# Decayed-neighbour layer: the weight matrix applied to the aggregated rows, and x normalised by column blocks

## The chip, the cores and the metric

The kernel runs on one core of a Trainium2 chip. The metric is device time in microseconds of one launch; the program is written in Bass, with every engine's instructions and semaphores placed by hand.

## The reference

`x` is 4096 x 64 in float32, `adj` is 4096 x 4096 with ones at about one place in a thousand.

```python
h = jnp.maximum(_layernorm(x, axis=-1), 0.0)
support = h @ weight
mask = (adj != 0).astype(support.dtype)
rank = jnp.cumsum(mask, axis=1)
deg = rank[:, -1:]
k = jnp.minimum(deg, float(MAX_NEIGH))          # MAX_NEIGH = 100
pos = rank - (deg - k)
w = mask * jnp.where(pos > 0, DECAY ** (k - pos), 0.0)   # DECAY = 0.5
x = x + (w @ support + bias)
```

So each row of `adj` gives its neighbours weights that halve from one to the next, counted from the right end, and the last 100 neighbours count. The 67 MB of `adj` are the bulk of what is read.

## The kernel before

**Tiling.** The 4096 rows of `adj` form four row blocks ("supers") of 8 tiles of 128 rows. The columns are cut from the right end into 32 column blocks of 127 and a last one of 32 (`BC = 127`, `TAIL = 32`, `ALL = 33`): one partition of the 128 is kept for the carry between blocks. Two streams (`st` 0 and 1) of row blocks run side by side, each over `STEPS = 66` steps (two row blocks of 33 column blocks). Stream 1 starts `DELAY` steps later. One step of one stream is an *entry*; `ENTRIES` lists all 132 in order, and with the delay of 2 entry 38 is step 20 of stream 0.

**An entry.** TensorE transposes 8 tiles of 128 x 128 (L612; read as the upper halves of the float32 words) into `tr_ps`. VectorE turns them into a 0/1 mask (L448). TensorE counts neighbours by a product with a matrix of -1 and +128 (L629), in two halves `g` of 512 rows each. ScalarE turns the counts into weights with an exponential (L380, `encode`). VectorE takes the count of row 0 out of the exponent's bits and puts it in as carry of the next column block (L466; L462 in two halves where a stream runs alone). Each half's weights are multiplied with `sp`, the support of that column block (L644). `sp` holds 64 columns of the support in float32r and 64 of what float32r leaves off, so the product gives 128 rows: high and low part. Products lag by some steps (`LAGS`, `FROM`, `FLUSH`, `DEFER` make the list `MADE`).

**Order of TensorE.** In the usual entry: count half 0, products of half 0, transposes of tiles 0 to 3, count half 1, products of half 1, transposes of tiles 4 to 7 (L693 to L699). From step `NEAR` on, transposes run two steps ahead. A single `tr_ps` for each stream means that the next transposes of a stream wait for its last mask.

**Support.** `x` is loaded by row blocks (L259, L368), summed and centred by VectorE (L471, L493), squared by ScalarE (L387), scaled by GpSimd (L315, L319), transposed by TensorE (L574), rectified by ScalarE into `h_t` (L398), multiplied by the weight in 66 products of 64 columns (L587, L590), and copied as high and low part into `sp` (L405, L481). This runs in four sets during entries 0 to 15. Since `h_t` has columns of `x`'s rows on its free axis, a column block of 127 at any offset is a slice of it. GpSimd later adds the bias to `x_sb`.

**End of a row block.** ScalarE copies the accumulator (L420), TensorE transposes it back with `ident` (`turn`, L653), VectorE adds high part (L517) and low part (L519) to `x_sb`, and the result is stored. The next row block's first product of that stream waits for this (L640).

**Transfers.** SP issues all of `adj` in chunks of 4 column blocks (32 chunks, four buffers; the first four chunks in nine smaller pieces), each later chunk when the buffer's old one has been transposed (L283). Chunk 0, 2, 4 and so on belong to stream 0.

Of the kernel before, what the change touches and what calls it, by code (L numbers as in the profile page):

```python
# [7 lines left out]
P = 128  # L8
MAX_NEIGH = 100
EPS = 1e-5  # L10


def decayed_neighbour_layer(nc, x, adj, weight, bias, out):

# [18 lines left out]
    ACT = mybir.ActivationFunctionType  # L33
# [44 lines left out]
    assert TAIL == 32 and LB == 8 and SETS == 4  # L78
# [17 lines left out]
    with ctx:  # L96
# [8 lines left out]
        mask_tail = sb("mask_tail", [P, BR], BF16)  # L105
# [3 lines left out]
        xc = sb("xc", [P, 3, TILES, D], F32)  # L109
        scratch = sb("scratch", [P, 2, GR], F32)  # L110
        h_t = sb("h_t", [2 * D, 2, ROWS + TAIL], F32)
        stat = sb("stat", [P, 4, SETS, TILES], F32)
        power = sb("power", [P, TILES], F32)
        w_raw = sb("w_raw", [2 * D, D], F32)
        w_sb = sb("w_sb", [2 * D, D], F32)
        bias_sb = sb("bias_sb", [P, D], F32)
        ident = sb("ident", [P, P], F32)
# [5 lines left out]
        no_carry = sb("no_carry", [P, 1], F32)  # L123
# [6 lines left out]
        ht_zeroed = sem("ht_zeroed")  # L130
# [3 lines left out]
        fine_landed = [sem(f"fine_landed{i}") for i in range(2 * BUFS + 1)]  # L134
# [7 lines left out]
        ident_ready = sem("ident_ready")  # L142
        offset_ready = sem("offset_ready")
        no_carry_ready = sem("no_carry_ready")
        warm_ready = sem("warm_ready")
        cnt_tail_ready = sem("cnt_tail_ready")
        w_ready = sem("w_ready")
        x_summed = sem("x_summed")
        centred = [sem(f"centred{e}") for e in range(SETS)]
        squared = sem("squared")  # L150
        sq_summed = sem("sq_summed")
        root_ready = sem("root_ready")
        scaled = [sem(f"scaled{e}") for e in range(SETS)]
# [579 lines left out]
```

## Time and profile before

| | us |
|---|---|
| median of 3 runs | 228.22 |
| lowest, highest | 225.65, 228.54 |
| the profiled execution | 227.54 |
| its span | 225.8 |
| TensorE, VectorE, ScalarE, GpSimd busy | 210.5, 190.3, 193.1, 28.5 |
| DMA: 69.68 MB at a mean of | 309 GB/s |

How to read it: the span runs from the first to the last instruction of the profiled execution. Busy time counts where at least one instruction of an engine was running; instructions of one engine overlap at their edges, so a busy share near 100% doesn't by itself say that an engine can't go faster. L612 is line 612 of the kernel. A releaser ("<-") is what ended an engine's idle time.

### The profile page before, as it was taken

What the parts mean: (1) busy time and instruction counts of PE and PEld (TensorE: products, weight loads), DVE (VectorE), ACT (ScalarE), POOL (GpSimd) and SP (SyncE); (2) the same over time, 40 slices, a digit from 0 to 9 for tenths busy, and PEclk for the clock granted to TensorE, in tenths of its full rate; (3) what the DMA queues carried; (4) which work ended last, traced back from release to release, by engine and by line L of the source; (5) the groups of instructions that cost most, each with busy time, mean ns of one, the idle gap of its engine ahead of it and who ended that gap; (6) DMA issues with size and microseconds to landing.
All of it is one profiled execution on the core that took longest, in us unless ns stands there. A gap on an engine that the chain in (4) does not pass through costs nothing.

```text
span 225.8 us, 4533 instructions
## 1 busy us (share of the span) xinstructions
PE 210.5 (93%) x1722; PEld 132.5 (59%) x1722; DVE 190.3 (84%) x307; ACT 193.1 (85%) x289; POOL 28.5 (13%) x64
## 2 busy tenths in 40 slices
PE   6669889889999999999998999989999999999993
PEld 2355577666666666666655666556666666665552
DVE  7657968889999999999988799898999999999555
ACT  2446968889999999999999799979999999999860
POOL 5634558900000000000000000000000000000000
PEclk9988999999999999999999999999999999999999
DMA  7999999999799999999879699949999999900002
GB/s 191 344 352 352 346 377 386 377 355 354 277 389 347 387 361 391 368 391 376 287 286 361 233 394 387 383 173 350 388 389 384 389 384 392 335 7 0 3 0 94
DMA packets 40101, 69.68 MB, mean 309 GB/s; under 512 B 2064, under 2 KB 35088, under 8 KB 40080
## 3 DMA queue, kind: packets, MB, share of 16 engines
q1 hardware_dynamic: 39632, 68.96, 85.4%
q10 hardware_dynamic: 448, 0.43, 0.8%
q8 instruction: 14, 0.23, 0.4%
q14 instruction: 7, 0.06, 0.1%
HBM read 68.34 MB, written 1.05 MB: 307 GB/s over the span
## 4 chain that ended last, share of the span: by engine, by line
PE 77%; ACT 8%; DVE 7%; DMA 4%; SPq 2%; issue 1%; DVEq 0%
PE tr_ps L612 26%; PE acc_ps L644 24%; PE cnt_ps L629 22%; ACT wts L380 6%; DMA adj_sb<-in_adj 4%; PE acc_ps L587 3%; DVE mask_t L448 2%; DVE mask_t L466 2%; PE acc_ps L666 1%; DVE x_sb L517 1%; SPq L259 1%; SPq L248 1%; DVE x_sb L519 1%; ACT scratch L420 1%; PE acc_ps L653 1%
## 5 line engine op out<-in xcount | busy, mean ns | idle before, releaser
L380 ACT ACTIVATE wts<-cnt_ps,offset 128x512 fp32r<-128x512 f32 x264 | 179.8, 688 | 19.2 <-PE cnt_ps L629 15.6
L644 PE MATMUL acc_ps<-wts,sp 128*128 128x512 f32 x264 | 143.4, 560 | 1.5 <-DVE x_sb L519 1.5
L612 PE MATMUL tr_ps<-ident_h,adj_sb 128*128 128x128 bf16 x1056 | 103.5, 222 | 3.3 <-DVE mask_t L448 1.7
L612 PEld LDWEIGHTS tr_ps<-ident_h,adj_sb 128*128 128x128 bf16 x1056 | 62.3, 99 | 69.6 <-issue 42.4
L466 DVE TENSOR_SCALAR mask_t<-wts 1x1024 bf16<-1x1024 int32 x122 | 84.1, 690 | 21.2 <-ACT wts L380 12.6
L629 PE MATMUL cnt_ps<-mask_t,cnt_rest 128*128 128x512 bf16 x248 | 93.7, 380 | 3.3 <-DVE mask_t L466 1.2
L448 DVE TENSOR_SCALAR mask_t<-tr_ps 128x1024 bf16<-128x1024 bf16 x128 | 86.1, 674 | 3.7 <-PE tr_ps L612 3.2
L644 PEld LDWEIGHTS acc_ps<-wts,sp 128*128 128x128 f32 x264 | 49.9, 190 | 3.2 <-DVE x_sb L519 2.1
L629 PEld LDWEIGHTS cnt_ps<-mask_t,cnt_rest 128*128 128x128 bf16 x248 | 24.7, 100 | 7.1 <-DVE mask_t L466 3.1
L587 PE MATMUL acc_ps<-w_sb,h_t 128*128 128x64 f32 x64 | 10.0, 284 | 1.3 <-ACT h_t L398 1.3
L587 PEld LDWEIGHTS acc_ps<-w_sb,h_t 128*128 128x128 f32 x64 | 8.9, 200 | 1.7 <-ACT h_t L398 1.6
L363 POOL TENSOR_TENSOR x_sb<-x_sb,bias_sb 128x128 f32<-128x128 f32 x16 | 8.5, 568 | 0.3 <-POOL cnt_tail L354 0.3
L319 POOL TENSOR_TENSOR xc<-xc,stat 128x128 f32<-128x128 f32 (+1 forms) x14 | 7.2, 541 | 0.3
L398 ACT ACTIVATE h_t<-acc_ps 64x512 f32<-64x512 f32 x8 | 5.0, 621 | 2.3 <-PE acc_ps L574 2.2
L315 POOL TENSOR_TENSOR stat<-stat,power 128x8 f32<-128x8 f32 x4 | 6.7, 1670 | 0.3
L475 DVE TENSOR_REDUCE stat<-scratch 128x8 f32<-128x512 f32 x4 | 2.7, 676 | 2.8 <-ACT scratch L387 2.8
L566 PE MATMUL acc_ps<-mask_tail 128*128 128x512 bf16 x9 | 3.6, 584 | 1.5 <-DVE mask_tail L525 1.5
L387 ACT ACTIVATE scratch<-xc 128x512 f32<-128x512 f32 x4 | 2.5, 622 | 2.9 <-DVE xc L493 2.9
L517 DVE TENSOR_TENSOR x_sb<-acc_ps,x_sb 128x256 f32<-128x256 f32 x8 | 3.3, 414 | 1.7 <-PE acc_ps L653 1.7
L666 PE MATMUL acc_ps<-mask_tail 128*128 128x512 bf16 x15 | 4.8, 446 | 0.0
L519 DVE TENSOR_TENSOR x_sb<-acc_ps,x_sb 128x256 f32<-128x256 f32 x8 | 3.4, 425 | 0.3
L405 ACT ACTIVATE sp<-acc_ps,no_carry 128x512 fp32r<-128x512 f32 x4 | 2.7, 685 | 0.7 <-PE acc_ps L590 0.5
(61 smaller groups left out, 56.0 us busy)
## 6 DMA issues: line engine op xcount, KB each, us to landing
adj_sb<-in_adj SPq DMA_DIRECT2D x24, 2036.0 KB, 9.3
adj_sb<-in_adj SPq DMA_DIRECT2D x4, 2160.0 KB, 10.1
adj_sb<-in_adj SPq DMA_DIRECT2D x4, 1016.0 KB, 11.3
adj_sb<-in_adj SPq DMA_DIRECT2D x3, 1020.0 KB, 9.6
x_sb<-in_x SPq DMA_DIRECT2D x3, 256.0 KB, 9.0
out_x<-x_sb SPq DMA_DIRECT2D x3, 256.0 KB, 2.3
adj_sb<-in_adj SPq DMA_DIRECT2D x1, 512.0 KB, 5.1
adj_sb<-in_adj SPq DMA_DIRECT2D x1, 508.0 KB, 6.3
```

What stands on the lines that cost most here:

```text
L315: pool.tensor_tensor(stat[:, 3, e], stat[:, 2, e], power[:], ALU.pow).then_inc(root_ready, 1)
L319: pool.tensor_tensor(at, at, per_row(stat[:, 3, e, t:t + tiles], D), ALU.mult).then_inc(scaled[e], 1)
L363: pool.tensor_tensor(at, at, bias_sb[:].unsqueeze(1).broadcast_to([P, 2, D]), ALU.add).then_inc(x_biased, 1)
L380: act.activation(wts[st][:, j % SLOTS[st], group(g)], cnt_ps[:, g], ACT.Exp, bias=offset[:, kind:kind + 1], scale=LN2).then_inc(wts_ready, 1)
L448: dve.tensor_scalar(dst, tr_ps[st][0:rows], 0.0, None, ALU.not_equal).then_inc(mask_ready, 1)
L466: dve.tensor_scalar(dst, fields, CAP, 2.0 ** -23, ALU.min, ALU.mult).then_inc(carry_ready, 1)
L519: dve.tensor_tensor(tiles_of(q, g), parts[:, :, 1], tiles_of(q, g), ALU.add).then_inc(rows_summed[st][g], 1)
L587: end = pe.matmul(acc_ps[:, 2 + e % 2, b * D:(b + 1) * D], h_t[:, e % 2, at:at + P], w_sb[:], start=True, stop=True)
L612: end = pe.transpose(tr_ps[st][:, t * P:(t + 1) * P], words[:, :, 1], ident_h[:])
L629: pe.matmul(cnt_ps[:, g], weights[:], counts[:, group(g)], start=True, stop=True).then_inc(counted, 1)
L644: end = pe.matmul(acc_ps[:, 2 * st + g], sp[:, BLOCKS - n], wts[st][:, j % SLOTS[st], group(g)], start=n == 0, stop=True, skip_group_check ...
L666: pe.matmul(acc_ps[:, 0], mask_tail[:, 0:P], mask_tail[:, group(0)], start=True, stop=True)
```

## The change

The weight matrix is no longer applied to the normalised rows ahead of the aggregation. `sp` holds the normalised, rectified rows themselves, and the aggregated rows are multiplied by the weight at the end of each row block (`multiply` in place of `turn`): with the accumulator (128 rows: high and low part, which the stacked weight adds up) as stationary operand and 64 columns, it also turns the result back. So VectorE adds once, not twice.

For this, rows of `x` must lie as the column blocks do. `x` is loaded a second time into `xb`, with column block b's 127 rows on partitions 1 to 127, in nine sets of 2 to 4 blocks: four sets among the first pieces of `adj` and five behind chunks 4, 5, 6, 10 and 8 (set 8 behind chunk 8, set 7 behind chunk 10). `x` by row blocks is loaded behind chunks 12, 15, 20 and 21. Set 0 is centred by VectorE and squared by ScalarE; the other eight by GpSimd, in operations of 2 blocks. The schedule of the sets runs from entry 0 to entry 59. The transposes of `x`, `h_t`, the rectifying from PSUM, `ident` and the overlap copies are gone.

In the usual entry TensorE's order becomes count half 0, products of both halves, count half 1, all 8 transposes. `DELAY` is 1, each stream has its own `mask_tail`, `LAGS`, `FROM`, `FLUSH`, `NEAR`, `SLOTS` and `FILL` are others, and chunks 0 and 1 come in single blocks at first (11 pieces).

```diff
-    DELAY = 2
-    NEAR = (7, 4)
-    LAGS = (1, 7)
-    FROM = (4, 7)
-    FLUSH = 3
+    DELAY = 1
+    NEAR = (5, 6)
+    LAGS = (4, 2)
+    FROM = (3, 0)
+    FLUSH = 7
-    SLOTS = (6, 9)
-    SETS = SUPERS
-    LB = BLOCKS // SETS
+    SLOTS = (10, 10)
+    SETS = ((31, 33), (28, 31), (24, 28), (20, 24), (16, 20), (12, 16), (8, 12), (4, 8), (0, 4))
-    FILL = (3, 4, 4, 4, 0, 0, 0, 0)
-    SUM_AT = (None, 0, 1, 4)
...
+    FILL = (3, 2, 3, 3, 1, 1, 0)
+    SUM_AT = [None, 0]
+    SQUARES_AT = [1, 4]
+    HIGH_AT = [5, 11]
+    LOW_AT = [2, 5]
+    SQUARE_AT = 2
+    RELS = (16, 11, 11, 6)
+    for b0, b1 in SETS[2:]:
+        need = 2 * (BLOCKS + 1 - b1 + LAGS[0]) - DELAY
+        SUM_AT.append(need - RELS[0])
+        SQUARES_AT.append(need - RELS[1])
+        HIGH_AT.append(2 * need - RELS[2])
+        LOW_AT.append(need - RELS[3])
+    BLOCKS_AFTER = (4, 5, 6, 10, 8)
+    ROWS_AFTER = (12, 15, 20, 21)
+    SINGLES = 4
+    PIECES = [(0, b, b + 1) for b in range(SINGLES)] + [(0, b, b + 2) for b in range(SINGLES, CB, 2)]
+    PIECES += [(1, b, b + 1) for b in range(SINGLES - 2)] + [(1, b, b + 2) for b in range(SINGLES - 2, CB, 2)]
+    PIECES += [(place, b, b + 2) for place in (2, 3) for b in (CB, CB + 2)]
+    PIECES.sort(key=lambda piece: (piece[1] + DELAY * (piece[0] % 2), piece[0] % 2))
+    SETS_AFTER = (0, 3, 4, 6)
...
+            def load_blocks(e):
+                b0, b1 = SETS[e]
+                if b0 == 0:
+                    sp_.dma_start(xb[0:TAIL, 0], x[0:TAIL, :]).then_inc(xb_landed[e], 16)
+                    b0 = 1
+                lo = TAIL + (b0 - 1) * BC
+                sp_.dma_start(xb[1:P, b0:b1], x[lo:lo + (b1 - b0) * BC, :].rearrange("(b p) d -> p b d", p=BC)
+                              ).then_inc(xb_landed[e], 16)
+            for at, piece in enumerate(PIECES):
+                columns(*piece).then_inc(fine_landed[at], 16)
+                if at in SETS_AFTER:
+                    e = SETS_AFTER.index(at)
+                    sp_.wait_ge(xb_zeroed, 3 if e else 1)
+                    load_blocks(e)
...
                 columns(i, c * CB, (c + 1) * CB).then_inc(adj_landed[i % BUFS], 16)
+                if i in BLOCKS_AFTER:
+                    load_blocks(len(SETS_AFTER) + BLOCKS_AFTER.index(i))
+                if i in ROWS_AFTER:
+                    load_x(ROWS_AFTER.index(i))
...
+            def centre(e):
+                b0, b1 = SETS[e]
+                pool.wait_ge(x_summed, e + 1)
+                pool.tensor_scalar(stat[:, 1, set_of(e)], stat[:, 0, set_of(e)], -1.0 / D, None, ALU.mult).then_inc(mean_ready, 1)
+                pool.wait_ge(mean_ready, e)
+                for b in range(b0, b1, 2):
+                    to = min(b + 2, b1)
+                    pool.tensor_tensor(xb[:, b:to], xb[:, b:to], per_row(stat[:, 1, b:to], D), ALU.add
+                                       ).then_inc(centred[e], 1)
...
+                    pool.tensor_tensor(squares_of(e)[:, b - b0:to - b0], xb[:, b:to], xb[:, b:to], ALU.mult).then_inc(squared, 1)
...
             def high(e):
-                act.activation(sp[:, b:b + LB, 0:D], sup_ps(e), ACT.Copy, scale=no_carry[:, 0:1]
-                               ).then_inc(high_ready, 1)
+                act.wait_ge(scaled[e], pairs(e))
+                act.activation(sp[:, set_of(e), 0:D], xb[:, set_of(e)], ACT.Relu).then_inc(high_ready, 1)
...
             def low(e):
+                dve.scalar_tensor_tensor(sp[:, set_of(e), D:2 * D], xb[:, set_of(e)], 0.0, sp[:, set_of(e), 0:D],
+                                         ALU.max, ALU.subtract).then_inc(parts_ready, 1)
...
-                parts = acc_ps[:, 2 * st + g].rearrange("p (t h d) -> p t h d", h=2, d=D)
-                dve.tensor_tensor(tiles_of(q, g), parts[:, :, 0], tiles_of(q, g), ALU.add).then_inc(high_added[st][g], 1)
-                dve.wait_ge(high_added[st][g], s + 1)
-                dve.tensor_tensor(tiles_of(q, g), parts[:, :, 1], tiles_of(q, g), ALU.add).then_inc(rows_summed[st][g], 1)
+                sums = acc_ps[:, 2 * st + g, 0:GT * D].rearrange("p (t d) -> p t d", d=D)
+                dve.tensor_tensor(tiles_of(q, g), sums, tiles_of(q, g), ALU.add).then_inc(rows_summed[st][g], 1)
...
-            def turn(st, g, s):
+            def multiply(st, g, s):
                 pe.wait_ge(acc_copied[st][g], s + 1)
                 for t in range(GT):
-                    end = pe.transpose(acc_ps[:, 2 * st + g, t * P:(t + 1) * P], copy_of(st, g)[:, t * P:(t + 1) * P], ident[:])
-                end.then_inc(turned[st][g], 1)
+                    end = pe.matmul(acc_ps[:, 2 * st + g, t * D:(t + 1) * D], copy_of(st, g)[:, t * P:(t + 1) * P], w_sb[:],
+                                    start=True, stop=True)
+                end.then_inc(multiplied[st][g], 1)
...
-                    for g in range(2):
-                        count(i, g)
-                        products(i, g)
-                        for nxt in ahead:
-                            transpose(nxt, g)
-                        norm_work(i, g)
+                    count(i, 0)
+                    products(i, 0)
+                    products(i, 1)
+                    count(i, 1)
+                    for nxt in ahead:
+                        transpose(nxt, 0)
+                        transpose(nxt, 1)
```

## Rows read from the trace of the kernel before

**Rows 1.** The page: span, busy time of the engines, DMA in 40 slices.

```profile
span 225.8 us, 4533 instructions
...
PE 210.5 (93%) x1722; PEld 132.5 (59%) x1722; DVE 190.3 (84%) x307; ACT 193.1 (85%) x289; POOL 28.5 (13%) x64
...
DMA  7999999999799999999879699949999999900002
GB/s 191 344 352 352 346 377 386 377 355 354 277 389 347 387 361 391 368 391 376 287 286 361 233 394 387 383 173 350 388 389 384 389 384 392 335 7 0 3 0 94
```

**Rows 2.** The page: the chain that ended last, shares of the span by line.

```profile
PE tr_ps L612 26%; PE acc_ps L644 24%; PE cnt_ps L629 22%; ACT wts L380 6%; DMA adj_sb<-in_adj 4%; PE acc_ps L587 3%; DVE mask_t L448 2%; DVE mask_t L466 2%; PE acc_ps L666 1%; DVE x_sb L517 1%; SPq L259 1%; SPq L248 1%; DVE x_sb L519 1%; ACT scratch L420 1%; PE acc_ps L653 1%
```

**Rows 3.** Groups by line, 60 to 100 us: xcount | busy, mean ns | idle before.

```profile
L380 ACT ACTIVATE wts<-cnt_ps,offset 128x512 fp32r<-128x512 f32 x57 | 39.2, 688 | 1.0
L644 PE MATMUL acc_ps<-wts,sp 128*128 128x512 f32 x58 | 33.7, 581 | 0.0
...
L466 DVE TENSOR_SCALAR mask_t<-wts 1x1024 bf16<-1x1024 int32 x29 | 19.8, 681 | 3.7 <-ACT wts L380 1.4
```

**Rows 4.** Timeline of TensorE, steady state and a row of eight transposes: start, us, what.

```profile
79.96 0.38 PE L629 MATMUL cnt_ps<-mask_t,cnt_rest 128*128 128x512 bf16 x1
...
80.68 0.38 PE L629 MATMUL cnt_ps<-mask_t,cnt_rest 128*128 128x512 bf16 x1
...
81.13 0.40 PE L612 MATMUL tr_ps<-ident_h,adj_sb 128*128 128x128 bf16 x4
81.37 0.38 PE L629 MATMUL cnt_ps<-mask_t,cnt_rest 128*128 128x512 bf16 x1
...
41.20 0.62 PE L612 MATMUL tr_ps<-ident_h,adj_sb 128*128 128x128 bf16 x8
```

**Rows 5.** Timeline of ScalarE: two exponentials in a row.

```profile
215.38 1.27 ACT L380 ACTIVATE wts<-cnt_ps,offset 128x512 fp32r<-128x512 f32 x2 [1.46 <-PE cnt_ps L629]
```

**Rows 6.** Stretches: length, busy of each engine, PEclk, DMA share, GB/s.

```profile
9.00:13.00 4.00, 1.75 (x9) 0.65 (x7) 3.11 (x5) 2.26 (x4) 2.02 (x4) 1.00 1.09 345
13.00:17.00 4.00, 3.25 (x26) 2.84 (x27) 2.57 (x5) 1.24 (x3) 1.85 (x2) 0.74 1.09 354
31.00:36.00 5.00, 4.34 (x44) 3.74 (x45) 2.88 (x5) 4.24 (x7) 4.56 (x10) 1.00 1.05 390
```

**Rows 7.** DMA issues by line: count, KB each, us from issue to landing.

```profile
x_sb<-in_x SPq DMA_DIRECT2D x3, 256.0 KB, 9.0
...
adj_sb<-in_adj SPq DMA_DIRECT2D x1, 512.0 KB, 5.1
...
w_raw<-in_L_gnn_weight ACTq DMA_DIRECT2D x2, 16.0 KB, 4.8
```

**Rows 8.** Stretches, exponentials of L380 alone (an instruction across a border counts twice).

```profile
0.00:82.00 82.00, 52.78 (x79) 0.98 1.01 346
```

**Rows 9.** Groups by line and form, whole span: GpSimd's power and multiplication.

```profile
L315 POOL TENSOR_TENSOR stat<-stat,power 128x8 f32<-128x8 f32 x4 | 6.7, 1670 | 0.3
L319 POOL TENSOR_TENSOR xc<-xc,stat 128x128 f32<-128x128 f32 x12 | 5.8, 514 | 0.2
```

**Rows 10.** Timelines of a handover: VectorE's sums, TensorE's wait, ScalarE's idle time.

```profile
123.53 0.42 DVE L519 TENSOR_TENSOR x_sb<-acc_ps,x_sb 128x256 f32<-128x256 f32 x1
...
124.01 0.73 PE L644 MATMUL acc_ps<-wts,sp 128*128 128x512 f32 x2 [0.73 <-DVE x_sb L519]
...
125.24 0.69 ACT L380 ACTIVATE wts<-cnt_ps,offset 128x512 fp32r<-128x512 f32 x1 [1.23 <-PE cnt_ps L629]
```

**Rows 11.** Timeline of VectorE: two carries with GpSimd busy beside them.

```profile
33.03 0.82 DVE L466 TENSOR_SCALAR mask_t<-wts 1x1024 bf16<-1x1024 int32 x1 [1.52 <-ACT wts L380]
...
45.16 1.00 DVE L466 TENSOR_SCALAR mask_t<-wts 1x1024 bf16<-1x1024 int32 x1 [0.27 <-ACT wts L380]
```

**Rows 12.** Waits from 60 to 100 us: us in total, times, longest.

```profile
PEld tr_ps L612 <- DVE mask_t L448: 5.7, 21, 0.3
```

**Rows 13.** Timeline of TensorE at the end: eight transposes back in a row.

```profile
218.87 1.09 PE L653 MATMUL acc_ps<-ident,scratch 128*128 128x128 f32 x8 [0.18 <-ACT scratch L420]
```

More of the change, by code:

```diff
@@ L104, in decayed_neighbour_layer @@
         mask_t = [sb(f"mask_t{st}", [P, 2, BR], BF16) for st in range(2)]
-        mask_tail = sb("mask_tail", [P, BR], BF16)
+        mask_tail = [sb(f"mask_tail{st}", [P, BR], BF16) for st in range(2)]
         wts = [sb(f"wts{st}", [P, SLOTS[st], BR], FR) for st in range(2)]
@@ L129, in decayed_neighbour_layer @@
         tail_zeroed = sem("tail_zeroed")
-        ht_zeroed = sem("ht_zeroed")
+        xb_zeroed = sem("xb_zeroed")
+        xb_landed = [sem(f"xb_landed{e}") for e in range(len(SETS))]
         x_landed = [sem(f"x_landed{q}") for q in range(SUPERS)]
@@ L133, in decayed_neighbour_layer @@
         bias_landed = sem("bias_landed")
-        fine_landed = [sem(f"fine_landed{i}") for i in range(2 * BUFS + 1)]
+        fine_landed = [sem(f"fine_landed{i}") for i in range(len(PIECES))]
         adj_landed = [sem(f"adj_landed{i}") for i in range(BUFS)]
@@ L355, in _ @@
             pool.sem_inc(cnt_tail_ready, 1)
+            for e in range(2, len(SETS)):
+                centre(e)
+                square(e)
+                scale(e)
             pool.wait_ge(bias_landed, 16)
-            pool.wait_ge(centred[0], 1)
             for q in range(SUPERS):
-                pool.wait_ge(centred[SETS - 1 - q], 1)
+                pool.wait_ge(x_landed[q], 16)
                 for t in range(0, TILES, 2):
@@ L444, in mask @@
                 if n == BLOCKS:
-                    dst, rows = mask_tail[0:TAIL], TAIL
+                    dst, rows = mask_tail[st][0:TAIL], TAIL
                 else:
@@ L473, in sum_squares @@
             def sum_squares(e):
-                dve.wait_ge(squared, e + 1)
-                dve.tensor_reduce(stat[:, 2, e], scratch[:, e % 2].rearrange("p (t d) -> p t d", d=D), X, ALU.add
-                                  ).then_inc(sq_summed, 1)
+                dve.wait_ge(squared, 1 + sum(pairs(of) for of in range(1, e + 1)))
+                dve.tensor_reduce(stat[:, 2, set_of(e)], squares_of(e), X, ALU.add).then_inc(sq_summed, 1)
             def low(e):
-                b = first_block(e)
@@ L565, in _ @@
             for _ in range(WARM_UPS):
[L566 to L592 removed]
+                pe.matmul(acc_ps[:, 0], mask_tail[0][:, 0:P], mask_tail[0][:, group(0)], start=True, stop=True)
             def transpose(i, g):
@@ L600, in transpose @@
                     if n < BLOCKS:
-                        if j == 0 and st == 0:
-                            pe.wait_ge(fine_landed[2 * BUFS], 16)
-                        elif place < BUFS:
-                            pe.wait_ge(fine_landed[2 * place + k // 2], 16)
+                        if place < BUFS:
+                            piece = [at for at, (of, b0, _) in enumerate(PIECES) if (of, b0) == (place, n)]
+                            if piece:
+                                pe.wait_ge(fine_landed[piece[0]], 16)
                         elif k == 0:
@@ L634, in products @@
                     if s == 0:
-                        if st == 0 and n % LB == 0:
-                            pe.wait_ge(parts_ready, n // LB + 1)
-                        elif n == 0:
-                            pe.wait_ge(parts_ready, SETS + 1)
+                        for e in range(len(SETS)):
+                            if st == 0 and BLOCKS - n == SETS[e][1] - 1:
+                                pe.wait_ge(parts_ready, e + 1)
                     elif n == 0:
```

229 lines of the change are left out of this document (68 added, 161 removed).

## The prediction

> **What bounds the kernel now.** I read the page first: its span, busy shares and slices [rows 1]. TensorE is busy 93%, VectorE 84%, ScalarE 85%; the DMA slices stand at 8 to 9 tenths and over 340 GB/s for nearly the whole adjacency stream. The chain that ended last has TensorE's transposes, products and counts at 26, 24 and 22% of the span [rows 2]. The reader should see two things there: TensorE sets the pace, and the transfers are close behind it.
>
> The groups between 60 and 100 us [rows 3] have 58 products and 57 exponentials, that is 29 entries in 40 us, at two of each. An entry is one column block of one row block: 8 transposes, 2 counts, 2 products. In the timeline [rows 4] counts start at 79.96, 80.68 and 81.37: an entry lasts 1.41 us. ScalarE is not the bound although it looks busy: an exponential lasts 0.69 us, but [rows 5] shows two in 1.27 us, so the next starts 0.58 us after the last. VectorE has a mask and a carry of 0.68 us per entry, 1.36 us at most, and it overlaps the edges of two by some 0.07 us each; I take 0.19 us of slack in each entry.
>
> The stream itself: the last window with 2036-byte pieces carries 390 GB/s, those with 1020-byte pieces 354 [rows 6]. Over 16 DMA engines that is one descriptor per 83.5 ns and one per 46.0 ns on each. The line through both is 8.5 ns plus 0.0368 ns per byte. It puts 508 bytes at 27.2 ns and 256 bytes at 17.9 ns. A chunk holds four entries and is 1024 descriptors of 2036 bytes, 64 per engine: 64 x 83.5 ns = 5.34 us, against 4 x 1.41 = 5.63 us of computing. The stream has 5% to spare, no more.
>
> **The transfers of the change.** Adjacency bytes stay. Six first pieces become single blocks: 6 x 64 x 27.2 ns = 10.4 us, and five pairs, 5 x 64 x 46.0 = 14.7 us. Packets start near 2.5 us (1.08 MB in the first 5.6 us at about 350 GB/s [rows 1]), so the first four chunks are in near 28 us. Added are nine loads of x by column block. Block b goes to 127 partitions, one row of 256 bytes each: 32 x 127 = 4064 descriptors, 13 blocks among the first pieces and the others behind chunks 4, 5, 6, 8 and 10, on the same queue of SP. Chunk 11 is the first that stands behind all of them.
>
> What these loads cost depends on how a copy over 127 partitions is shared out. Every copy of the kernel before goes over 128 or 64 partitions [rows 7] (512 KB is 128 x 8 x 512 bytes, 256 KB is 128 x 2048, 16 KB is 64 x 256), numbers that 16 divides. 127 is prime: it has no equal split over 16 engines, nor over any number but one. The two ends are an even spread, 4064 x 17.9 ns / 16 = 4.5 us per engine, and one engine that carries all: 4064 x 17.9 ns = 72.7 us on that engine. I take the second. A chunk has landed when all 16 engines have delivered their share, and each engine works its queue in order, so the loaded one holds back every later chunk. The Trainium skill, page "DMA: Bandwidth & Descriptors", section "Why a DMA increments its semaphore by 16 and not by 1", says that a copy issued from SP runs on the largest number of engines up to 16 that divides the slowest dimension of both sides, and names 127 partitions as a case of one engine. By that rule the sum is the one with 72.7 us; without it, the one with 4.5. No row here shows it.
>
> Chunk 11 on the loaded engine: 2.5 + 10.4 + 14.7 + 8 x 5.34 (chunks 4 to 11) + 72.7 + 0.3 (bias, weights) + 0.7 (landing) = 144.0 us. Its first block is transposed in entry 38, so entry 39 cannot have its first exponential before 145.0 us. In the kernel before, that exponential is the 79th and is under way at 82.0 us [rows 8]. So entry 39 comes 63.0 us later. Everything that the change does before it lies under the wait and is worth nothing. After it chunks come every 5.34 us again and computing sets the pace.
>
> **The rest of the kernel**, 143.8 us from 82 us on:
> - Normalisation on TensorE goes (66 products of 64 columns, 16 transposes), ScalarE loses the rectifying and three squares. All of it lay before 50 us: under the wait, 0.
> - VectorE gets nine sums, nine sums of squares and nine lows of 128 to 256 elements instead of four of 512 each. The nearest row is 128x256 in 0.42 us [rows 10]; below it lies 0 (the slack of 0.19 us per entry). After entry 39 come seven of these, at 0.15 us beyond the slack 1.0 us, and three of ScalarE's highs of some 0.4 us, at 0.1 beyond its own slack 0.3. Bounds 0 to 3 us, the contention below included; I take 1.3.
> - GpSimd's centring, squares and scaling: 512 ns per 128x128 operation, 1.67 us per power [rows 9], some 5 us in each 11 us. GpSimd was busy 4.6 of the 5 us from 31 to 36 us [rows 6], and a carry there took 0.82 us, a later one 1.00 [rows 11], against 0.68 in steady state [rows 3]. The carry is in the loop. Bounds per carry 0 and 0.32 us. The Trainium skill, "GPSIMD Engine Reference", section "1. Specifications", says that GpSimd's SBUF interfaces are shared with VectorE and contended in its two-port modes; the trace agrees, with 1.00 against 0.68 us. By rule and by row the sum is the same here, since most of this work falls under the wait; it matters only in the even spread.
> - Pairing the products: order count, product, product, count, 8 transposes. A count with its product takes 0.45 us either way and a transpose 0.056 in a row of eight [rows 4], so the floor of an entry is 1.36 us in both orders. What goes is the wait of transposes on a mask in the middle of an entry [rows 12]. Bounds 0 and 0.045 us per entry; over some 55 entries I take 1.9 us gained.
> - Handover of an accumulator (twice): the sums drop from four of 0.42 us to two and TensorE's wait for them from two to one [rows 10]; ScalarE's idle 1.23 us and its neighbours shrink. The multiplications take the place of as many transposes, at 0.12 us each [rows 13]. Bounds 0 and 2.4; I take 1.7 for both.
> - The end: one entry alone instead of two, fewer products left over, one addition per half; but 12 products stand before the last count. Bounds -1 to 2; I take 0.8.
> - GpSimd's wait for the bias, x's second load by rows (1 MB in four copies, 3 us at 350 GB/s) and the stores are hidden: 61 of 66 steps pass before the last sums need them. Uncovered they would cost those 3 us.
>
> Sum: 225.8 + 63.0 + 1.3 - 1.9 - 1.7 - 0.8 = 285.7 us of span. The profiled execution took 227.5 for its span of 225.8, 0.7 below the median of 228.2. With that 1.7: **287 us**.
>
> **Rivals.**
> 1. *Even spread* (the other side: faster). Then chunk 7 lands at 2.5 + 25.1 + 4 x 5.34 + 3.6 (25 blocks spread) + 1.0 = 53.6 us and chunk 9 at 64.9, and the stream binds until entry 30. Entry 31 follows at 66 us, 4 to 5 ahead of before (82.0 less eight entries); the norm work gives back some 2 us until entry 60 on VectorE and through carries; then -1.7 -1.9 -0.8. Time 228.2 - 6 = 222 us. For it: all copies shown here ran evenly. Against: 127 can't be divided. Point from which it decides: with k engines the load is 72.7/k us each; the change breaks even when chunk 11 lands at 84 us, which takes six engines. Chance 0.17.
> 2. *Even spread, but GpSimd is the brake*: carries at 1.00 us instead of 0.68 in 60% of eight entries (1.5 us), three VectorE operations of 0.35 and one high of 0.35 uncovered, 2.9 us per set. After entry 30 that hits 4.6 sets, 13.3 us in place of the 2 of rival 1: 233.5 us. For it: the longer carry of [rows 11]. Against: the other lay beside a GpSimd that was as busy, and took 0.82. Chance 0.03.
> 3. *One engine, but cheap or dear descriptors*: by bytes alone at the rate of 2036-byte pieces, 256 bytes take 10.5 ns, 42.7 us in all: 257 us. If they cost as much as 508 bytes, 110.5 us: 325 us. A 256-byte piece lies near the line, so these are bounds. A loaded engine may also run faster while the others idle; that pulls downward. Part of the likeliest case.
>
> **The numbers.** One engine: 0.80. Even spread 0.20, of which 0.12 faster, 0.06 within, 0.02 slower. Within 2% is about what a measurement of this kernel can tell from no change. Faster 0.12, same 0.06, slower 0.82. The range takes the likeliest case with a descriptor between 9 and 22 ns: 250 to 304; that is 9 to 22 x 4064 in place of 72.7 us, 36 to 89 us.
>
> **What the profile will show.** If right: the DMA slices fall to half or less from the first blocks until about 140 us and then return to over 380 GB/s; TensorE waits for adj_sb from DMA in the first half, over 50 us in total; block loads take over 8 us beyond an even one to land; the span of one entry after 150 us is 1.36 to 1.41 us. If TensorE idles so, the granted clock falls in that stretch, from 2.4 towards 1.2 GHz, as from 13 to 17 us before (0.74), after TensorE had been idle for over half of 9 to 13 us [rows 6]; that lies under the wait. Wrong: DMA slices at 9 throughout and entry 39 near 78 us. Then the block loads were spread, and the other steps are tested: first four chunks in by 31 us, carries up to 1.00 us in the norm stretch, ScalarE's idle at the handovers below 0.9 us.

## The result, and the profile after

The changed kernel takes 280.39 us (median of 4, 280.12 to 280.61) where the kernel before takes 227.58 (median of 4): a ratio of 1.233, 95% interval 1.225 to 1.242. It is slower, by 52.8 us, and 6.6 us below the 287 that was forecast. The profiled execution's span is 278.7 us, 52.9 more than the 225.8 of [rows 1]. A kernel's executions fall into a fast and a slow state; the ratios compare fast ones alone, and of the profiles used here only that of the kernel cut at 124 is of a slow one (241.4 us, its three fast ones 236.8 to 239.9).

In the changed kernel L259 issues the adjacency, L279 the block loads; L581 are the transposes, L598 the counts, L612 the products, L621 the multiplications by the weight; L460 is the mask, L478 the carry, L414 the exponential, L433 the accumulator's copy.

The page after, the same lines as [rows 1], with the clock:

```profile
span 278.7 us, 4435 instructions
...
PE 222.3 (80%) x1641; PEld 148.8 (53%) x1670; DVE 185.0 (66%) x307; ACT 184.2 (66%) x282; POOL 53.8 (19%) x112
...
PEclk9675556986787779797799999999999999999995
DMA  2831659928172949739999989849999999970002
GB/s 81 229 89 45 203 134 350 364 92 305 24 297 60 394 174 324 283 116 392 387 389 392 387 311 392 295 168 384 397 386 386 387 386 387 391 287 2 0 0 76
```

A slice is 7 us. Until the 18th the DMA rate jumps between 24 and 394 GB/s; from the 19th on (125 us) it stands near 390, with a few dips, as it did before. The chain that ended last, which was TensorE's own work in [rows 2]:

```profile
DMA 29%; PE 23%; DVE 22%; SPq 16%; ACT 6%; issue 2%; DVEq 0%
DMA adj_sb<-in_adj 29%; SPq L259 13%; DVE mask_t L478 12%; DVE mask_t L460 9%; PE acc_ps L612 7%; PE cnt_ps L598 7%; PE tr_ps L581 6%; ACT wts L414 5%; PE acc_ps L621 3%; SPq L279 1%; SPq L289 1%; DVE mask_tail L460 0%; SPq L291 0%; ACT scratch L433 0%; DVEq L477 0%
```

Transfers and SP's issuing are 45% of the span. SP's timeline (start, us, what) shows that the issuing instructions themselves stand still: four pieces of the adjacency take 15.19 us to issue and a whole chunk 12.79, where an undisturbed one takes 0.54, as the last line does. A full queue is the likely reason; no row shows the queue.

```profile
8.73 1.49 SPq L279 DMA_DIRECT2D xb<-in_x  x1
10.26 7.00 SPq L259 DMA_DIRECT2D adj_sb<-in_adj  x1
...
28.20 15.19 SPq L259 DMA_DIRECT2D adj_sb<-in_adj  x4
...
49.66 12.79 SPq L259 DMA_DIRECT2D adj_sb<-in_adj  x1
...
126.55 0.54 SPq L259 DMA_DIRECT2D adj_sb<-in_adj  x1
```

TensorE's side of it, from the waits after (us in total, times, longest) and from the timeline at the chunk that the forecast named, chunk 11:

```profile
PEld tr_ps L581 <- DMA adj_sb<-in_adj: 47.7, 13, 9.0
PE tr_ps L581 <- DMA adj_sb<-in_adj: 42.5, 10, 8.1
```

```profile
129.74 1.03 PE L581 MATMUL tr_ps<-ident_h,adj_sb 128*128 128x128 bf16 x8 [4.83 <-DMA adj_sb<-in_adj]
```

Chunk 11 lands at 129.7 us; entry 39's first exponential is at 131.2, 49 us later than the 82.0 of [rows 8]. Stretches after (length, busy of PE, PEld, DVE, ACT, POOL, then PEclk, DMA share, GB/s):

```profile
0.00:130.00 130.00, 79.65 (x496) 49.63 (x506) 62.94 (x110) 55.59 (x87) 30.05 (x74) 0.76 0.62 205
20.00:40.00 20.00, 7.98 (x35) 3.65 (x35) 6.11 (x12) 4.36 (x8) 6.71 (x20) 0.50 0.38 100
140.00:160.00 20.00, 19.50 (x167) 13.18 (x168) 19.48 (x34) 19.09 (x31) 9.59 (x16) 1.00 1.05 389
```

What lies in the gaps of the DMA rate can be read from shorter stretches of the same trace:

```profile
33.00:38.00 5.00, 2.11 (x11) 0.93 (x9) 1.67 (x4) 2.28 (x5) 2.14 (x6) 0.50 0.08 18
83.00:88.00 5.00, 4.91 (x25) 3.35 (x26) 2.31 (x4) 2.07 (x3) 0.00 (x0) 0.53 0.08 18
```

All 16 engines together show 1.05 to 1.09 [rows 6], so one of them is 0.07. In both stretches the share is 0.08, and the trace's packets there are all of 256 bytes: one engine works through the rows of x, and the others are idle. Of the 128 stretches of 1 us between 2 and 130 us, 39 show this same 0.08 and 18 GB/s. At 18 GB/s a row of 256 bytes takes 14.2 ns.

### The profile page after: what moved, and what is told of

The parts are those of the page before. It is cut to its first block, busy times and chain, and to the rows that moved or that the text cites. A ratio compares the mean times of both kernels' runs of the same rounds, so it can differ in the third digit from the quotient of the medians.

```text
span 278.7 us, 4435 instructions
## 1 busy us (share of the span) xinstructions
PE 222.3 (80%) x1641; PEld 148.8 (53%) x1670; DVE 185.0 (66%) x307; ACT 184.2 (66%) x282; POOL 53.8 (19%) x112
## 3 DMA queue, kind: packets, MB, share of 16 engines
q1 hardware_dynamic: 46137, 70.31, 71.3%
HBM read 69.39 MB, written 1.05 MB: 253 GB/s over the span
## 4 chain that ended last, share of the span: by engine, by line
DMA 29%; PE 23%; DVE 22%; SPq 16%; ACT 6%; issue 2%; DVEq 0%
DMA adj_sb<-in_adj 29%; SPq L259 13%; DVE mask_t L478 12%; DVE mask_t L460 9%; PE acc_ps L612 7%; PE cnt_ps L598 7%; PE tr_ps L581 6%; ACT wts L414 5%; PE acc_ps L621 3%; SPq L279 1%; SPq L289 1%; DVE mask_tail L460 0%; SPq L291 0%; ACT scratch L433 0%; DVEq L477 0%
## 5 line engine op out<-in xcount | busy, mean ns | idle before, releaser
L414 ACT ACTIVATE wts<-cnt_ps,offset 128x512 fp32r<-128x512 f32 x264 | 177.8, 688 | 71.7 <-PE cnt_ps L598 61.1
L581 PE MATMUL tr_ps<-ident_h,adj_sb 128*128 128x128 bf16 x1056 | 89.6, 234 | 45.1 <-DMA adj_sb<-in_adj 42.5
L612 PE MATMUL acc_ps<-wts,sp 128*128 128x512 f32 x264 | 112.4, 512 | 0.6 <-ACT wts L414 0.6
L581 PEld LDWEIGHTS tr_ps<-ident_h,adj_sb 128*128 128x128 bf16 x1056 | 76.9, 106 | 66.5 <-DMA adj_sb<-in_adj 47.7
L460 DVE TENSOR_SCALAR mask_t<-tr_ps 128x1024 bf16<-128x1024 bf16 x128 | 86.4, 675 | 35.9 <-PE tr_ps L581 35.8
L478 DVE TENSOR_SCALAR mask_t<-wts 1x1024 bf16<-1x1024 int32 x123 | 85.6, 696 | 27.0 <-ACT wts L414 21.7
L598 PE MATMUL cnt_ps<-mask_t,cnt_rest 128*128 128x512 bf16 x221 | 90.6, 415 | 2.5 <-DVE mask_t L478 1.1
L612 PEld LDWEIGHTS acc_ps<-wts,sp 128*128 128x128 f32 x264 | 53.4, 203 | 6.4 <-ACT wts L414 1.1
L598 PEld LDWEIGHTS cnt_ps<-mask_t,cnt_rest 128*128 128x128 bf16 x248 | 25.5, 103 | 42.6 <-ACT wts L414 26.1
L401 POOL TENSOR_TENSOR x_sb<-x_sb,bias_sb 128x128 f32<-128x128 f32 x16 | 10.5, 687 | 26.4 <-DMA x_sb<-in_x 26.4
L423 ACT ACTIVATE sp<-xb 128x256 fp32r<-128x256 f32 (+2 forms) x9 | 3.5, 393 | 13.8 <-POOL xb L342 13.8
L621 PE MATMUL acc_ps<-w_sb,scratch 128*128 128x64 f32 x64 | 9.4, 310 | 0.6 <-ACT scratch L433 0.6
L621 PEld LDWEIGHTS acc_ps<-w_sb,scratch 128*128 128x128 f32 x64 | 9.2, 226 | 1.0 <-ACT scratch L433 0.9
L338 POOL TENSOR_TENSOR stat<-stat,power 128x4 f32<-128x4 f32 (+2 forms) x9 | 9.2, 1020 | 0.7
L352 POOL TENSOR_TENSOR xb<-xb,stat 128x128 f32<-128x128 f32 (+1 forms) x16 | 8.7, 566 | 0.7
L342 POOL TENSOR_TENSOR xb<-xb,stat 128x128 f32<-128x128 f32 (+1 forms) x17 | 8.2, 502 | 0.7
L348 POOL TENSOR_SCALAR stat<-stat 128x4 f32<-128x4 f32 (+1 forms) x8 | 3.7, 467 | 21.7 <-DVE stat L482 21.5
L362 POOL TENSOR_TENSOR scratch<-xb 128x128 f32<-128x128 f32 (+1 forms) x16 | 7.9, 511 | 0.0
L598 PE MATMUL cnt_ps<-mask_t,cnt_first 128*128 128x512 bf16 x7 | 2.8, 450 | 3.2 <-DVE mask_t L460 3.2
```

Of the source, the lines that this page charges most:

```text
L338: pool.tensor_tensor(root, at, power[:, 0:b1 - b0], ALU.pow).then_inc(root_ready, 1)
L342: pool.tensor_tensor(xb[:, b:to], xb[:, b:to], per_row(stat[:, 3, b:to], D), ALU.mult).then_inc(scaled[e], 1)
L352: pool.tensor_tensor(xb[:, b:to], xb[:, b:to], per_row(stat[:, 1, b:to], D), ALU.add).then_inc(centred[e], 1)
L401: pool.tensor_tensor(at, at, bias_sb[:].unsqueeze(1).broadcast_to([P, 2, D]), ALU.add).then_inc(x_biased, 1)
L414: act.activation(wts[st][:, j % SLOTS[st], group(g)], cnt_ps[:, g], ACT.Exp, bias=offset[:, kind:kind + 1], scale=LN2).then_inc(wts_ready, 1)
L460: dve.tensor_scalar(dst, tr_ps[st][0:rows], 0.0, None, ALU.not_equal).then_inc(mask_ready, 1)
```

## The experiments

Line numbers shift by one to fifteen among the kernels made from before, and likewise among those made from after. A `...` in a cut stands for lines left out, such as the counts that waits must reach. All ratios are to the kernel before, timed beside the kernel on the same chip.

### Are the loads over 127 partitions the cause, and by one engine?

**After, each block load cut at partition 112** (numbers that 16 and 15 divide):

```diff
-    sp_.dma_start(xb[1:P, b0:b1], x[lo:lo + (b1 - b0) * BC, :].rearrange("(b p) d -> p b d", p=BC)
-                  ).then_inc(xb_landed[e], 16)
+    rows = x[lo:lo + (b1 - b0) * BC, :].rearrange("(b p) d -> p b d", p=BC)
+    for p0, p1 in ((0, 112), (112, BC)):
+        sp_.dma_start(xb[1 + p0:1 + p1, b0:b1], rows[p0:p1]).then_inc(xb_landed[e], 16)
...
```

> The changed kernel with each block load cut in two copies, over 112 partitions (7 x 16) and over the other 15. If the copy over 127 partitions, carried by one DMA engine, is the cause, its 57 us (4064 rows at the 14 ns at which they follow each other in the trace of after) spread over 15 or 16 engines become some 4 us: chunk 11 lands near 73 us instead of 129.7, and the time is about 222 us (rival 1 of the prediction). If instead GpSimd's load, TensorE's low clock or the later supply by SP is the cause, it stays at 270 to 280.

**The same cut at 124 and 3:**

```diff
-    for p0, p1 in ((0, 112), (112, BC)):
+    for p0, p1 in ((0, 124), (124, BC)):
```

> The same cut at 124 and 3 partitions. 124 is 4 x 31: if a copy runs on the largest number of engines up to 16 that divides its partitions, four engines carry 31 rows of each block and three of them one more: 32 x 32 x 14 ns = 14 us on the fullest. Chunk 11 then lands near 83 to 87 us, and the time is about 230 to 233 us, between e1 and the changed kernel. If what counts is only that 127 is odd or prime and every other number spreads evenly, it equals e1.

**Before, plus the nine loads over 127 partitions** (without the separate 32 rows of the last block) into a tile that nothing reads, at the change's places in SP's queue:

```diff
+            def load_blocks(b0, b1):
...
+            load_blocks(31, 33)
...
+            load_blocks(28, 31)
...
+            load_blocks(24, 28)
...
+            load_blocks(20, 24)
...
+                if i in (4, 5, 6, 10, 8):
+                    b = (16, 12, 8, 4, 1)[(4, 5, 6, 10, 8).index(i)]
+                    load_blocks(b, (20, 16, 12, 8, 4)[(4, 5, 6, 10, 8).index(i)])
```

> The kernel before, with nothing changed but that the nine block loads are added at the places of the change, into a tile that nobody reads. One engine: 57 us more on it ahead of chunk 11, so 72 + 57 = 129 us for its landing instead of 76, and a time of about 275 to 282 us, as bad as the whole change. Rival (the loads are harmless, the slowdown comes from the new schedule of the engines): 228 to 231 us.

**Before, plus the same loads cut at 112:**

```diff
-                for p0, p1 in ((0, BC),):
+                for p0, p1 in ((0, 112), (112, BC)):
```

> The kernel before with the same added loads, each cut at 112 and 15 partitions. One engine theory: 1 MB more, spread, some 4 us of transfer beside a stream that has some slack after 50 us: 227 to 231 us. If the count of descriptors or the number of copies on SP's queue were the cause, it would be as slow as e3 or slower, as it has 18 copies instead of nine.

| kernel | us | ratio, 95% |
|---|---|---|
| after | 280.39 | 1.233 (1.225 to 1.242) |
| before, loads over 127 added | 278.52 | 1.224 (1.219 to 1.228) |
| after, cut 124 + 3 | 238.69 | 1.047 (1.039 to 1.054) |
| before, loads 112 + 15 added | 229.47 | 1.008 (1.005 to 1.012) |
| after, cut 112 + 15 | 229.32 | 1.009 (1.005 to 1.012) |

Loads whose data nobody uses bring the whole loss into the kernel before (+51.0 us), and the same bytes in copies of 112 and 15 partitions bring 2.0. Cutting them in the changed kernel takes 51.1 us away. The cut kernel still is not the 222 us that was expected of it: its chunk 11 landed at 80.3 us and not near 73 (see rival 1 below). The page of the changed kernel cut at 112:

```profile
span 225.8 us, 4473 instructions
...
DMA  5999999999999999999999949999999999900002
GB/s 171 290 297 329 347 360 352 338 348 376 360 376 361 366 389 385 390 391 389 369 384 367 327 150 338 388 390 388 386 387 386 388 385 391 368 24 0 0 0 94
```

and of before with the 127-partition loads, with its waits:

```profile
span 278.1 us, 4542 instructions
...
DMA  4832629966281967929999998799969999980002
GB/s 123 267 91 87 197 62 338 355 215 235 92 296 30 366 242 265 344 53 388 390 390 390 387 317 298 252 396 387 351 215 387 389 386 387 388 333 2 2 0 77
```

```profile
PEld tr_ps L627 <- DMA adj_sb<-in_adj: 43.9, 9, 12.3
```

The saw teeth are those of the changed kernel. The cut at 124 lies between. Its chunk 11 came at 90.6 us, 10 us behind that of the kernel cut at 112:

```profile
90.55 1.03 PE L582 MATMUL tr_ps<-ident_h,adj_sb 128*128 128x128 bf16 x8 [1.97 <-DMA adj_sb<-in_adj]
```

and in a stretch whose packets are all rows of x, its trace shows four times the share and the rate of the lone engine above, that is four engines:

```profile
21.00:22.00 1.00, 1.00 (x9) 0.77 (x9) 0.46 (x1) 1.00 (x2) 0.00 (x0) 0.50 0.32 73
```

The landing is 6.5 us behind the break-even of 84 in rival 1, and the kernel is 11 us slower than before. It was expected at 230 to 233 us and took 6 to 9 more by its median. Its stream ran later than the sum (90.6 instead of 83 to 87 us). Its profiled execution, the longest of the four, also shows TensorE at a lower clock at its end (0.74 over the last 18.5 us); how much of that the other three had is not known.

**Is it the place in SP's queue?** Before, plus 127-partition loads of four blocks issued by ScalarE:

```diff
+                if i % 3 == 1 and i < 24:
+                    load_blocks(max(1, 29 - 4 * (i // 3)), 33 - 4 * (i // 3))
```

> e3 (before, with the 127-partition loads into an unread tile) with the loads issued by ScalarE after entries 1, 4, 7 to 22, eight loads of 4 blocks, 32 blocks in all. If what matters is the work of the one DMA engine, whichever queue it comes from, its 57 us are still there and the time is 265 to 285 us. If what matters is that they stand in SP's own queue in front of adj, it falls to 228 to 240.

281.07 us, ratio 1.235 (1.227 to 1.244). Another queue saves nothing. But the wait had moved, so this run doesn't separate the causes cleanly: ScalarE itself stood in its issues, 49 us in all.

```profile
24.12 17.20 ACTq L426 DMA_DIRECT2D xb<-in_x  x1
...
41.37 1.27 ACT L382 ACTIVATE wts<-cnt_ps,offset 128x512 fp32r<-128x512 f32 x2 [16.50 <-issue]
```

**One block at a time**, so that no load is long:

```diff
+                if i % 4 == 1 and i < 4 * BLOCKS:
+                    load_blocks(32 - i // 4, 33 - i // 4)
```

> The kernel before plus the 32 column blocks of x over 127 partitions, one block of 127 rows at a time, issued by ScalarE after every fourth entry (1, 5, ... 125) into a tile that nothing reads. SP's queue holds the adjacency alone, and 127 descriptors at a time are too few to stand ScalarE still as the 508 of e11_before_127_act_queue did. If what counts is the work on the one DMA engine: 127 rows at 14 ns are 1.8 us for each chunk of 5.34 us on that engine, 7.1 us against 5.63 us of computing for four entries, so the stream becomes the bound and 32 x 1.8 = 57 us come in less what the stream has of slack (0.3 us a chunk, 9 us) and of lead (up to three buffers, some 10 to 17 us): 255 to 275 us, with TensorE waiting for adj_sb all through. If what counted was the place in SP's queue (a load ahead of the next chunk), or ScalarE standing in its issue: 228 to 232 us, with DMA slices as before.

274.78 us, ratio 1.203 (1.197 to 1.210): at the upper end of the 255 to 275 of the engine theory, far from the 228 to 232 of the other. The place of the wait was expected wrongly once more, however. Its waits:

```profile
PEld cnt_ps L639 <- issue: 35.4, 13, 7.1
ACT wts L382 <- issue: 34.3, 8, 7.3
```

TensorE hardly waits for `adj_sb`. About half of the 32 issues take 0.23 us, but others stand, one for 7.9 us, and together they hold ScalarE for 49 us, about the 47 that the kernel lost; the adjacency beside them runs at 269 GB/s from 60 to 100 us. In its gaps one engine is at work again:

```profile
60.00:63.00 3.00, 3.00 (x16) 1.74 (x15) 1.28 (x2) 1.73 (x3) 0.00 (x0) 0.50 0.07 24
```

The trace has 64 packets in these 3 us, 32 of 256 bytes and 32 of 2036: the lone engine takes rows of x from ScalarE's queue and pieces of adjacency from SP's by turns. So another queue doesn't take the rows out of the adjacency's way. The same 4064 rows cost 47 to 54 us whether they stand in SP's queue in nine lumps, in ScalarE's in eight, or in 32 pieces. What all share is the number of partitions, and the one engine. Who waits differs: TensorE for adjacency in one case, ScalarE in its own issues in the other two.

### What is the rest of the change worth?

**The changed kernel with copies of 112 and 15, and the halves in the order of before:**

```diff
-    count(i, 0); products(i, 0); products(i, 1); count(i, 1)
-    for nxt in ahead: transpose(nxt, 0); transpose(nxt, 1)
+    for g in range(2):
+        count(i, g); products(i, g)
+        for nxt in ahead: transpose(nxt, g)
```

> e1 with the order of the kernel before in the usual entry (count, product, transposes of tiles 0 to 3, then the same for the other half). In e1 an entry after the handovers lasts 1.36 us, before 1.41. If pairing is what takes the 0.045 us out (the transposes no longer wait for a mask in the middle of an entry), the entry is 1.40 to 1.41 us again and the time is e1 plus 2.5 to 4 us: 232 to 233. If the delay of 1, the lags or the ten slots do it, the entry stays at 1.36 and the time at 229.

233.43 us, 1.024 (1.019 to 1.030); spans 230.7 against 225.8. Pairing is worth 4.9 us by the profiles, 4.1 by the medians (of two sets of runs). The entry was 1.40 us again after the handovers, so the delay of 1, the lags and the slots are not what makes it 1.36.

**Before, paired from entry 16 on:**

```diff
+    if i >= 16:
+        count(i, 0); products(i, 0); products(i, 1); count(i, 1)
+        for nxt in ahead: transpose(nxt, 0); transpose(nxt, 1)
+    else:
+        for g in range(2):
+            count(i, g)
...
```

> The kernel before with only the pairing, from entry 16 on, when its normalising is done. Some 105 entries at 0.045 us less: 4 to 5 us, so 223 us, faster than both kernels. Rival: the stream of adj cannot feed it (a chunk takes 5.34 us, four entries at 1.36 take 5.44), or the handovers and the end with their two long pauses take it back: 226 to 228.

222.23 us (220.84 to 223.84), 0.9745 (0.970 to 0.979): **faster than both kernels.** Its TensorE, against [rows 4], and its waits from 60 to 100 us, against [rows 12]:

```profile
80.27 0.38 PE L629 MATMUL cnt_ps<-mask_t,cnt_rest 128*128 128x512 bf16 x1
...
81.63 0.38 PE L629 MATMUL cnt_ps<-mask_t,cnt_rest 128*128 128x512 bf16 x1
...
82.99 0.38 PE L629 MATMUL cnt_ps<-mask_t,cnt_rest 128*128 128x512 bf16 x1
```

```profile
PEld cnt_ps L629 <- ACT wts L380: 8.2, 30, 0.3
```

An entry lasts 1.36 us, exactly the floor that the forecast gave, where before took 1.41. The wait for the mask is gone from the list; the one left is of weight loads only, and TensorE is busy without a gap from 60 to 80 us.

**GpSimd's work made thin.** The operations of sets 2 to 8 one column wide, so most of `x` goes in without its normalising; cut kernel otherwise:

```diff
+    w = D if e < 2 else 1
-    pool.tensor_tensor(xb[:, b:to], xb[:, b:to], per_row(stat[:, 1, b:to], D), ALU.add
+    pool.tensor_tensor(xb[:, b:to, 0:w], xb[:, b:to, 0:w], per_row(stat[:, 1, b:to], w), ALU.add
...
```

> e1 with GpSimd's additions, squares and multiplications of sets 2 to 8 narrowed from 64 columns to 1, so that x is left without most of its normalising; the count of instructions, waits and VectorE's sums stay (and VectorE clears two quarter tiles at the start). From entry 31 to 64 an entry of e1 lasts 1.46 us, 1.36 later. If GpSimd beside the carries is what slows them, it goes to 1.40 or less and the time to 226 to 227. If VectorE's own sums, ScalarE's highs or the stream set it, it stays at 1.44 or more and the time at 229.

227.06 us, 0.998 (0.994 to 1.001). Between entries 31 and 64 it takes 1.416 us an entry, the cut kernel 1.464 (counted on ScalarE's timelines), so GpSimd's width is 1.6 us over those 33 entries, about half of what the stretch costs over 1.36. That lies between the two answers expected (1.40 or less, 1.44 or more); the other half was not separated.

**The end: last counts ahead of stream 1's remaining products** (the third argument picks the stream; the new lines stand behind the counts; cut kernel otherwise):

```diff
-                        products(i, 0)
-                        products(i, 1)
+                        products(i, 0, 0)
+                        products(i, 1, 0)
...
+                    if k >= STEPS:
+                        products(i, 0, 1)
+                        products(i, 1, 1)
```

> e1 with the last entry's count placed after stream 0's 8 products and ahead of stream 1's 4, instead of behind all 12. In after and e1 ScalarE idles 2.39 us before its last two exponentials while TensorE works these 12 off. If the last count was held by them and not by the carry, the end comes about 1 us earlier: 228.3 us. If the carry holds it, nothing changes.

**Transposes in place of the multiplications** (cut kernel; the weight is left out altogether):

```diff
-    end = pe.matmul(acc_ps[:, 2 * st + g, t * D:(t + 1) * D], copy_of(st, g)[:, t * P:(t + 1) * P], w_sb[:],
-                    start=True, stop=True)
+    end = pe.transpose(acc_ps[:, 2 * st + g, t * P:(t + 1) * P], copy_of(st, g)[:, t * P:(t + 1) * P], ident[:])
...
```

> e1 with the multiplications of the aggregated rows replaced by as many transposes (8 of 128 columns in float32 for a row block, as in the kernel before), so the weight is never applied and the sums add the wrong columns; all waits stay. In e1 a row block's multiplications are 16 instructions in 1.95 us, the transposes of before 8 in 1.09. If that is why the handovers cost 5.1 us there (entries 64 to 92, against 28 entries at 1.36), this run has 3.4 us, an end some 1 us shorter, and 227 us. If the cause is that both streams now hand over in adjacent entries, it stays near 5 us.

They took 227.18 us, 0.996 (0.993 to 0.999), and 226.44 us, 0.996 (0.993 to 1.000). From entry 128's first exponential to the end of the span the cut kernel takes 15.7 us (210.1 to 225.8), the first of these 14.7, the second 14.3. What lies there, TensorE's timelines of the cut kernel, then of the last counts ahead:

```profile
213.41 3.11 PE L613 MATMUL acc_ps<-wts,sp 128*128 128x512 f32 x12
216.45 0.60 PE L599 MATMUL cnt_ps<-mask_tail,cnt_tail 33*128 33x512 bf16 x2
...
218.67 2.00 PE L622 MATMUL acc_ps<-w_sb,scratch 128*128 128x64 f32 x16 [0.55 <-ACT scratch L434]
```

```profile
214.02 2.20 PE L615 MATMUL acc_ps<-wts,sp 128*128 128x512 f32 x8
216.15 0.60 PE L599 MATMUL cnt_ps<-mask_tail,cnt_tail 33*128 33x512 bf16 x2
216.68 1.43 PE L615 MATMUL acc_ps<-wts,sp 128*128 128x512 f32 x5
```

and with transposes back:

```profile
219.43 1.09 PE L625 MATMUL acc_ps<-ident,scratch 128*128 128x128 f32 x8 [0.55 <-ACT scratch L437]
```

A row block's multiplications are 16 instructions and 2.00 us, its transposes 8 and 1.09. Against the cut kernel's 1.009 both medians are lower by 1.2%, 2.8 us, two to three times what these ends show. The three weren't timed in one set, and the cut kernel's profiled execution was the fastest of its ten, so the profiles' 1.0 and 1.4 us are what I use; the rest stays open.

**Paired before with this end** (the same diff as for the last counts):

> e6 (before, paired) with e8's order at the end: stream 1's products behind the last counts where it runs alone. In e6 two entries run alone with 6 products on TensorE ahead of the counts. If they hold the last counts as in e1, 0.5 to 1 us less than e6: 221.5 us. If the carry sets it, the same as e6.

223.46 us, 0.981 (0.976 to 0.985), against 0.9745 without it: nothing gained. Before's own end was not held up so.

## Why the prediction was right, and where its steps missed

**One engine carries the block loads.** Right, and shown: by the loads alone, by the cut, by the cut that leaves part of it, and by the stretches in which the trace has one engine at work (share 0.08) or four (0.32). The Trainium skill, "DMA: Bandwidth & Descriptors", section "Why a DMA increments its semaphore by 16 and not by 1", says how many engines share a copy: the largest number up to 16 that divides the slowest dimension of both sides. The traces agree for 127 partitions (one engine, 280.4 us) and 124 (four, 238.7); for 112 with 15 no stretch shows the number of engines by itself, but the time (229.3) and DMA slices of 9 fit.

**4064 rows at 17.9 ns.** The mis-sized term. The stretches above give 14.2 ns a row, 58 us for all. The landing says the same: with the forecast's other terms (71.3 us up to chunk 11) the 129.7 leaves 58.4 us, 14.4 ns a row. These other terms may have been a little short too, as in the cut kernel, whose chunk 7 landed at 57.0 us instead of 53.6. So some 14 ns, 55 to 59 us instead of 72.7, and entry 39 at 131.2 instead of 145.0, 13.8 us early. The line of [rows 6] was drawn through pieces of 1020 and 2036 bytes with all 16 engines busy. Whether it fails because 256 bytes lie far below its two points, or because a lone engine is quicker, as rival 3 allowed, no run separates.

**After entry 39** the forecast was 140.7 us and 147.5 passed. First exponentials of entries, counted on ScalarE's timelines, two to an entry:

| | before | after | after, cut at 112 | before, paired |
|---|---|---|---|---|
| entry 31 | 70.5 | 113.5 | 69.5 | 69.8 |
| entry 39 | 81.8 | 131.2 | 81.2 | 80.7 |
| entry 64 | 117.0 | 169.4 | 117.8 | 114.7 |
| entry 92 | 160.6 | 212.6 | 161.0 | 158.0 |
| entry 128 | 211.1 | 261.5 | 210.1 | 207.0 |
| span | 225.8 | 278.7 | 225.8 | 221.5 |

- *Pairing, -1.9.* Too small a gain. The mechanism and the entry of 1.36 us were right, but it is worth 4.9 us in the cut kernel and 4.3 in the kernel before (spans with and without), 3.6 and 3.2 of them after entry 39, where the forecast counted. It took some 55 entries at less than the full 0.045; the gain holds in nearly all of the 93.
- *Norm work, +1.3.* Too small a cost. Entries 39 to 64 took 38.2 us after and 35.2 before, +3.0 despite the pairing. The cut kernel took 36.6 and the paired before 34.0, so the smaller operations and GpSimd beside them cost 2.6 us. The other 1.6 us is after's own, beside a lower clock: 0.94 granted over that stretch where the cut kernel had 1.00, and 0.50 still from 131 to 134 us, just after the long wait; at 129.74 eight transposes took 1.03 us where they take 0.61 at full clock. Carries grew, to 0.88 us at the longest between 84 and 112 us in the cut kernel, less than the 1.00 of [rows 11].
- *Handovers, -1.7.* Missed. The cut kernel needs 43.2 us for entries 64 to 92 and the paired before 43.3, so the fewer sums brought 0.1 us. ScalarE's wait was to fall below 0.9 us and didn't. Timelines after, TensorE and ScalarE:

```profile
184.60 1.95 PE L621 MATMUL acc_ps<-w_sb,scratch 128*128 128x64 f32 x16
186.39 0.38 PE L598 MATMUL cnt_ps<-mask_t,cnt_rest 128*128 128x512 bf16 x1
```

```profile
186.81 0.69 ACT L414 ACTIVATE wts<-cnt_ps,offset 128x512 fp32r<-128x512 f32 x1 [1.40 <-PE cnt_ps L598]
```

  The count stands behind 16 multiplications. The failed step is "the multiplications take the place of as many transposes": the trace has 64 where before had 32, at 0.12 us each (and a transpose, 1.09 us for eight in [rows 13], is 0.14). They aren't all of it: with transposes back the wait was 0.38 us, but the stretch only 0.3 us shorter (42.9 us). A delay of one entry also puts all four copies of both streams within 3.2 us on ScalarE; whether that is the rest was not tried.
- *The end, -0.8.* Wrong in sign. From entry 128 on before takes 14.7 us, the cut kernel 15.7: the 12 products ahead of the last count (1.0) and the doubled multiplications (1.4) against what the shorter sums bring. After takes 17.2, since TensorE's clock fell as well:

```profile
272.25 3.51 PE L621 MATMUL acc_ps<-w_sb,scratch 128*128 128x64 f32 x16
```

  That row of 16 took 2.10 us in the cut kernel, and the granted clock from 272 to 278 us was 0.50, 1.2 GHz.

Against before, from entry 39 on: +3.0 (to 64), -0.4 (to 92), -1.6 (to 128), +2.5 (the end), and 0.2 because before's entry 39 stood at 81.8, not 82.0. That is +3.7, where the forecast had -3.1. The landing 13.8 us early and a rest dearer by 6.8 make the 7.0 us by which the forecast span was too long: two misses of opposite sign, and the second hid half of the first. That 287 came within 6.6 us is partly luck.

**Rival 1, even spread, 222 us.** The cut kernel is that rival built, and it is no gain: 229.3. By its profile the start brought 1.0 us and not 4.5, since its pieces landed later than the sum (chunk 7 at 57.0, first four chunks in at 32.3 instead of 28). Against the paired before (221.5 of span) it stands at -0.3 at entry 31, +3.4 from there to 64, -0.1 and +0.1 to 92 and 128, and +1.2 at the end: all of the change but the pairing costs 4.3 us in the profiles (7.1 by the medians, timed in different sets), about what the pairing brings. So an even spread ends within 2% of before, where the forecast gave it mostly "faster": rival 1 had the landings too early, the norm work too cheap and the end with the wrong sign. Rival 2's 233.5 overstated GpSimd: its width is 1.6 us. Rival 3's bounds, 10.5 and 27 ns, held the 14.

**What the profile was to show.** DMA returned to 390 GB/s: yes, at 125 us rather than 140. "Half or less" until then: no, 0.62 on average, in saw teeth between one engine and all 16. TensorE's waits for adj_sb: 47.7, not over 50. The clock fell to 0.50 where TensorE was busy 8 of 20 us (20 to 40 us), under the wait as said. The landing of block loads stands in no row, so that claim can't be judged. Not foreseen: SP's own issuing, 13% of the chain. In the cut kernel a chunk of adjacency takes 0.55 us to issue, so this too comes from the one engine.

## What to carry to other kernels

Look at the number of partitions of every small copy before its bytes: 1 MB over 127 partitions cost 51 us here, and 2 us as copies over 112 and 15. Where an engine waits in the middle of a loop body, put work of the same inputs together, as the paired products did for 5.5 us by the medians. And build the rival's version as well as the undoing of the change: the other terms of a sum are only tested once the large one is gone.

## What the runs showed of the hardware that was not expected

- A lone loaded engine took a row of 256 bytes in about 14 ns (share 0.08, 18 GB/s), where the line through the even streams gave 17.9. A copy over 124 partitions showed four times that share and rate.
- While copies that lie on one engine were pending, whoever issued stood still: SP for 15.2 us over four pieces of adjacency and 12.8 us over one chunk, ScalarE for 17.2 us in one issue and, with 127 rows at a time, for up to 7.9 us. Moving the loads to another queue changed who waits, and hardly how long: the lone engine served both queues by turns, one packet of 256 bytes and one of 2036.
- A float32 product of 64 columns is two instructions in the trace, a float32 transpose of 128 columns one, at 0.12 to 0.14 us each.
